# A Mamba block with an FP6 layer: the output add, the logarithm and the history copy moved, and the skip term as column-tiled matmuls

## The diff under test

Four things are edited. The add of the output projection (`add_out`) goes from the start of its slot on VectorE to behind the slot's first decay and two input adds. The logarithm of the second tile (`ln_delta(n, 1)`), its split on GpSimd and its store go one slot earlier. The copy of the convolution's history goes from GpSimd to a DMA. The skip term is made by sixteen matmuls, 32 output rows by 128 columns each, of the convolved `x` (before it is turned into rows) with diagonals of D, made once; `xc` gets a third buffer, since it is now read until the skip term is formed.

```diff
-    E_RING, SZ_RING, DEC_RING, RING = 6, 5, 6, 4
+    E_RING, SZ_RING, DEC_RING, XC_RING, RING = 6, 5, 6, 3, 4
 ...
+            def keep_history(n):                                   # SyncE's list
+                sp.wait_ge(conv_done, DT * (n + 1))
+                sp.dma_start(xi[:, :, 0:HIST], xi[:, :, WT:WT + HIST]).then_inc(hist_kept, 16)
 ...
-                n = window_at(s, 0)
+                n = window_at(s, -1)
                 if n is not None:
                     store_ln(n, 1)
+                n = window_at(s, -10)
+                if n is not None:
+                    if n + 1 < W:
+                        keep_history(n)
 ...
-            def keep_history(n):                                   # GpSimd's list
-                pool.wait_ge(conv_done, DT * (n + 1))
-                pool.tensor_copy(xi[:, :, 0:HIST], xi[:, :, WT:WT + HIST]).then_inc(hist_kept, 1)
-            def times_d(n, j):
-                done = NT * n + j
-                pool.wait_ge(xrow_copied, done + 1)
-                if n:
-                    pool.wait_ge(h_summed, Q * (4 * (done - NT) + 1))
-                if done == 0:
-                    pool.wait_ge(out_weights, 16 * 2)
-                pool.tensor_tensor(dx[:, j, :], xr_sb[:, j, :], d_rep[:, :], ALU.mult).then_inc(dx_ready, 1)
 ...
-                n = window_at(s, -5)
-                if n is not None:
-                    times_d(n, 0)
-                n = window_at(s, -3)
-                if n is not None:
-                    times_d(n, 1)
-                n = window_at(s, -10)
-                if n is not None:
-                    keep_history(n)
+                n = window_at(s, -2)
+                if n is not None:
+                    split_ln(n, 1)
                 n = window_at(s, 15)
                 if n is not None:
                     ln2(n)
-                n = window_at(s, -1)
-                if n is not None:
-                    split_ln(n, 1)
 ...
-                n = window_at(s, -1)                               # ScalarE's list
+                n = window_at(s, -2)
                 if n is not None:
                     ln_delta(n, 1)
 ...
-                    pe.wait_ge(dx_ready, tile + 1)                 # in sum_state
+                    if tile == 0:
+                        pe.wait_ge(d_ready, DT)
                     if tile:
                         pe.wait_ge(gated, tile)
                     else:
                         pe.wait_ge(w_ffn_copied, 1)
-                    pe.matmul(y_ps[:, :], perm[:, :, :].rearrange("p q c -> p (q c)"), dx[:, j, :],
-                              start=True, stop=False)
+                    for k in range(DT):
+                        for q in range(Q):
+                            last = pe.matmul(y_ps[BLK * q:BLK * (q + 1), k * P:(k + 1) * P],
+                                             xc[:, n % XC_RING, k, j * P:(j + 1) * P]
+                                             .rearrange("p (c q) -> p q c", q=Q)[:, q, :],
+                                             d_diag[:, k, :], start=(k == 0), stop=False)
+                    last.then_inc(skip_added, 1)
 ...
+                if s == -13:                                       # VectorE's list
+                    dve.wait_ge(out_weights, 16 * 2)
+                    for d in range(DT):
+                        dve.tensor_scalar(d_diag[:, d, :], ident[:, :], d_sb[:, d:d + 1], None, ALU.mult)\
+                            .then_inc(d_ready, 1)
 ...
-                n = window_at(s, 15)
-                if n is not None:
-                    add_out(n)
                 n = window_at(s, 16)
                 if n is not None:
                     ln2_b(n)
 ...
                     spread_bc(n)
+                n = window_at(s, 15)
+                if n is not None:
+                    add_out(n)
                 n = window_at(s, 4)
                 if n is not None:
                     gate(n, 0)
```

More of the change, by code:

```diff
@@ L68, in mamba_fp6_tower @@
         conv_b_sb = sb("conv_b_sb", [P, DT])
-        d_rep = sb("d_rep", [P, DI])
+        d_sb = sb("d_sb", [P, DT])
         parts_sb = sb("parts_sb", [96, 2 * DI + DM], bf16)
         ident = sb("ident", [P, P])
-        perm = sb("perm", [P, Q, BLK])
         sel_v = sb("sel_v", [ROWS_V, NS, B8], bf16)
@@ L82, in mamba_fp6_tower @@
         xi = sb("xi", [P, DT, HIST + WT])
-        xc = sb("xc", [P, 2, DT, WT])
+        xc = sb("xc", [P, XC_RING, DT, WT])
         sz = sb("sz", [P, SZ_RING, DI])
@@ L88, in mamba_fp6_tower @@
         xr_sb = sb("xr_sb", [P, NT, DI])
-        dx = sb("dx", [P, NT, DI])
+        d_diag = sb("d_diag", [P, DT, P])
         rt = sb("rt", [ROWS_V, RING, Q, DI], bf16)
@@ L192, in mamba_fp6_tower @@
         xrow_copied = sem("xrow_copied")
-        dx_ready = sem("dx_ready")
+        d_ready = sem("d_ready")
+        skip_added = sem("skip_added")
         v_ready = sem("v_ready")
@@ L224, in mamba_fp6_tower @@
         f_added = sem("f_added")
-        CONSTS = 5
+        CONSTS = 4
         STATES = 3
@@ L261, in _ @@
             sp.dma_start(w_bc_sb[:, :, :], w_bc).then_inc(bc_weights, 16)
-            for dst, src in ((w_out_sb[:, :, :], w_out), (d_rep[:, :], d_skip.broadcast_to([P, DI]))):
+            for dst, src in ((w_out_sb[:, :, :], w_out), (d_sb[:, :], d_skip)):
                 sp.dma_start(dst, src).then_inc(out_weights, 16)
@@ L332, in _ @@
             pool.memset(ident[:, :], 0.0).then_inc(filled, 1)
-            pool.memset(perm[:, :, :], 0.0).then_inc(filled, 1)
             pool.memset(neg_half[:, :], -0.5).then_inc(consts_ready, 1)
@@ L336, in _ @@
             pool.memset(stage, 0.0).then_inc(stage_cleared, 1)
-            pool.wait_ge(filled, 2)
+            pool.wait_ge(filled, 1)
             pool.affine_select(out=ident[:, :], in_=ident[:, :], compare_op=ALU.not_equal, fill=1.0, base=0,
                                pattern=[[-1, P]], channel_multiplier=1).then_inc(consts_ready, 1)
-            pool.affine_select(out=perm[:, :, :], in_=perm[:, :, :], compare_op=ALU.not_equal, fill=1.0, base=0,
-                               pattern=[[-1, Q], [-Q, BLK]], channel_multiplier=1).then_inc(consts_ready, 1)
             pool.memset(xi[:, :, 0:HIST], 0.0).then_inc(consts_ready, 1)
@@ L420, in set_up @@
                 pool.memset(one3[:, :], 0.0).then_inc(filled, 1)
-                pool.wait_ge(filled, 3)
+                pool.wait_ge(filled, 2)
                 for r in range(PARTS):
@@ L487, in copy_xi @@
                 if n:
-                    act.wait_ge(hist_kept, n)
+                    act.wait_ge(hist_kept, 16 * n)
                 else:
@@ L494, in last_tap @@
             def last_tap(n, d):
[L495 to L499, removed]
+                if n >= XC_RING and d == 0:
+                    act.wait_ge(u_ready, NT * (n - XC_RING + 1))
+                    act.wait_ge(bc_ready, n - XC_RING + 1)
+                    act.wait_ge(xrow_ready, NT * (n - XC_RING + 1))
+                    act.wait_ge(skip_added, NT * (n - XC_RING + 1))
+                act.activation(xc[:, n % XC_RING, d, :], pj[d // 2][:, (d % 2) * WT:(d % 2 + 1) * WT], ACT.Identity,
                                bias=conv_b_sb[:, d:d + 1], scale=conv_w_sb[:, d, TAPS - 1:TAPS]).then_inc(tap_done, 1)
@@ L510, in silu_x @@
                 act.wait_ge(conv_done, DT * (n + 1))
-                act.activation(xc[:, n % 2, :, :], xc[:, n % 2, :, :], ACT.Silu).then_inc(xc_ready, 1)
+                act.activation(xc[:, n % XC_RING, :, :], xc[:, n % XC_RING, :, :], ACT.Silu).then_inc(xc_ready, 1)
             def softplus(n, j):
@@ L538, in copy_rows @@
                     act.wait_ge(x_stored[j], 16 * n)
-                    act.wait_ge(dx_ready, tile - NT + 1)
                 act.copy(xr_sb[:, j, :], pj[2 if j == 0 else 0][:, :]).then_inc(xrow_copied, 1)
@@ L701, in project_u @@
                 for k in range(DT):
-                    last = pe.matmul(bank[:, :], xc[:, n % 2, k, j * P:(j + 1) * P], w_eff[:, k, :],
+                    last = pe.matmul(bank[:, :], xc[:, n % XC_RING, k, j * P:(j + 1) * P], w_eff[:, k, :],
                                      start=False, stop=(k == DT - 1))
@@ L716, in turn_rows @@
                 for k in range(DT):
-                    last = pe.transpose(bank[:, k * P:(k + 1) * P], xc[:, n % 2, k, j * P:(j + 1) * P], ident[:, :])
+                    last = pe.transpose(bank[:, k * P:(k + 1) * P], xc[:, n % XC_RING, k, j * P:(j + 1) * P], ident[:, :])
                 last.then_inc(xrow_ready, 1)
@@ L725, in project_bc @@
                     for k in range(DT):
-                        last = pe.matmul(pj[2][:, i * WT:(i + 1) * WT], w_bc_sb[:, k, i * P:(i + 1) * P], xc[:, n % 2, k, :],
+                        last = pe.matmul(pj[2][:, i * WT:(i + 1) * WT], w_bc_sb[:, k, i * P:(i + 1) * P], xc[:, n % XC_RING, k, :],
                                          start=(k == 0), stop=(k == DT - 1))
@@ L885, in convolve @@
```

(6 more changed lines are left out.)

## The computation

```python
h = embedding[ids]
xz = layernorm(h) @ W_in;  x, z = split(xz)
x = silu(conv_b + sum(x shifted by k, times conv_w[:, k]))      # causal, 4 taps
delta, B, C = split(x @ W_xproj)
delta = softplus(delta @ W_dt + b_dt);  A = -exp(A_log)
for each token:                                                   # the recurrence
    state = exp(delta * A) * state + B * x
    y = sum(state * C over the 16 states) + x * D                 # x * D is the skip term
h = h + (y * silu(z)) @ W_out
h = h + fp6_quantized(layernorm(h)) @ fp6_quantized(W_ffn).T + bias
```

## Where the time went without the edit

| what | value |
|---|---|
| time, median of 3 runs | 2191.33 us (2188.05 to 2195.82) |
| profiled execution | 2195.24 us, span 2193.4 us |
| granted TensorE clock, mean | 0.851 |
| busy: TensorE matmul | 1699.3 us, 77% |
| busy: VectorE | 1927.9 us, 88% |
| busy: ScalarE | 1510.6 us, 69% |
| busy: GpSimd | 726.5 us, 33% |
| matmul with the permutation (line 638), one tile in the timeline | 1.02 us |

### Its profile

One profiled execution on the slowest core, in us unless ns is written; L12 is line 12 of the kernel. 1 busy time (PEld: TensorE's weight loads), 2 busy tenths in 40 slices (PEclk: granted clock), 3 DMA queues, 4 the chain that ended last, 5 costly groups with the idle time before them and its releaser, 6 DMA issues.

```text
span 2193.4 us, 24806 instructions
## 1 busy us (share of the span) xinstructions
PE 1699.3 (77%) x7460; PEld 815.7 (37%) x7460; DVE 1927.9 (88%) x2928; ACT 1510.6 (69%) x1894; POOL 726.5 (33%) x602
## 2 busy tenths in 40 slices
PE   6777788877887877787877887877887877778764
PEld 3333343433443433343433343443343433334222
DVE  4698899999899899999988989889999999998884
ACT  3687677677777677777667777677777677777650
POOL 4332324333223333233433233333233433232311
PEclk9888889888888888888988888888888888898766
DMA  4676676666666666667666666666666666667650
GB/s 116 170 181 161 157 179 163 172 166 158 160 178 166 162 174 156 164 169 176 171 168 151 163 162 175 162 167 156 162 168 177 173 173 153 167 161 183 167 147 15
DMA packets 92691, 353.58 MB, mean 161 GB/s; under 512 B 9387, under 2 KB 43898, under 8 KB 59408
## 3 DMA queue, kind: packets, MB, share of 16 engines
q1 hardware_dynamic: 89488, 349.90, 63.3%
q0 software_dynamic: 3072, 2.10, 0.5%
HBM read 307.14 MB, written 50.33 MB: 163 GB/s over the span
## 4 chain that ended last, share of the span: by engine, by line
DVE 48%; PE 23%; issue 10%; DMA 8%; ACT 8%; SPq 1%; POOL 1%; DVEq 0%; POOLq 0%; ACTq 0%
DVE g_ps L927 18%; DVE h L941 15%; PE pj L760 7%; DMA rt<-ln_rows 7%; DVE xc L886 5%; PE v_ps L624 4%; PE pj L702 3%; ACT dec L471 2%; PE pj L726 2%; PE y_ps L643 2%; PE pj L683 2%; DVE st L859 2%; ACT L588 1%; DVE dl L896 1%; DVE x L866 1%
## 5 line engine op out<-in xcount | busy, mean ns | idle before, releaser
L941 DVE SCALAR_TENSOR_TENSOR h<-xr,bs,g_ps 128x512 f32<-128x512 f32 x1024 | 719.9, 745 | 18.2
L471 ACT ACTIVATE dec<-v_ps 128x1024 f32<-128x1024 f32 x512 | 523.3, 1022 | 274.3 <-PE v_ps L624 273.9
L927 DVE TENSOR_TENSOR g_ps<-dec,h 128x1024 f32<-128x1024 f32 x512 | 657.8, 1285 | 33.2 <-ACT dec L475 7.8
L624 PE MATMUL v_ps<-rt,sel_v 72*128 72x512 bf16 x1024 | 355.4, 433 | 248.0 <-ACT dec L471 191.4
L475 ACT ACTIVATE dec<-dec 128x1024 f32<-128x1024 f32 x512 | 539.0, 1053 | 0.0
L643 PE MATMUL y_ps<-h,cw 128*32 128x512 f32 x2048 | 314.3, 689 | 173.5 <-DVE h L941 173.3
L624 PEld LDWEIGHTS v_ps<-rt,sel_v 72*128 72x128 bf16 x1024 | 67.9, 100 | 621.6 <-issue 509.7
L702 PE MATMUL pj<-w_eff,xc 128*128 128x512 f32 x512 | 247.1, 628 | 0.0
L371 POOL TENSOR_TENSOR ve<-mv,ln_eps 128x2 f32<-128x2 f32 x32 | 33.7, 1053 | 516.3 <-DVE mv L862 516.3
L886 DVE SCALAR_TENSOR_TENSOR xc<-xi,conv_w_sb,xc 128x256 f32<-128x256 f32 x384 | 188.4, 558 | 0.0
L396 POOL TENSOR_TENSOR dx<-xr_sb,d_rep 128x512 f32<-128x512 f32 x64 | 90.2, 1410 | 291.8 <-PE y_ps L643 291.0
(11 more groups left out here) (104 smaller groups left out, 2069.0 us busy)
## 6 DMA issues: line engine op xcount, KB each, us to landing
xr<-x_rows SPq DMA_DIRECT2D x256, 1024.0 KB, 7.2
ln_rows<-ln_parts SPq DMA_DIRECT2D x64, 384.0 KB, 8.0
rt<-ln_rows SPq DMA_DIRECT2D x256, 96.0 KB
x_rows<-xr_sb SPq DMA_DIRECT2D x64, 256.0 KB, 7.4
out<-e SPq DMA_DIRECT2D x64, 128.0 KB
w_in_sb<-in_w_in SPq DMA_DIRECT2D x1, 1024.0 KB, 4.8
xr<-in_w_xd_t SPq DMA_DIRECT2D x1, 1024.0 KB, 7.7
xr<-in_w_dt SPq DMA_DIRECT2D x1, 1024.0 KB, 10.1
```

The lines of the kernel that those rows point to most:

```text
L471: act.activation(dec[:, p % DEC_RING, :, :], v_ps[:, :, :], ACT.Exp).then_inc(v_taken, 1)
L624: last = pe.matmul(v_ps[:, i, :], sel_v[:, :, :].rearrange("p n b -> p (n b)"), rt[:, s % RING, 2 * k + i, :], start=True, stop=True)
L927: dve.tensor_tensor(g_ps[:, :, :], dec[:, p % DEC_RING, :, :], h[:, s % HALF, 2 * k:2 * k + 2, :], ALU.mult)\
L941: dve.scalar_tensor_tensor(out=h[:, hf, q, :], in0=xr[:, s % RING, q, :], scalar=bs[:, n % 2, step, q:q + 1], in1=g_ps[:, q % 2, :], op0=A ...
```

## Expected

The prediction took VectorE to bound the stage, busy 1927.9 of 2193.4 us. It summed 2191 - 100 (stall) - 14 (GpSimd's relief) + 10 (TensorE's added work) to about 2087 us, range 2048 to 2150.

## Measured

New time over old: 0.9594, so faster.

The kernel after takes 2103.72 us (median of 4 runs, 2096.66 to 2109.93), against 2192.93 us for the kernel before on the same occasion: a ratio of 0.9594, 95% interval 0.9558 to 0.9631, or 89 us less. The forecast was 2087 us, range 2048 to 2150.

The account below looks back on a forecast made before the run.

Parts of the forecast that it names:

- GpSimd's relief: GpSimd loses its products with D; every second of the 64 costs VectorE 0.45 us, so 14 us less.
- the 10 us charged for TensorE: Added time for the skip term's sixteen small matmuls: some 64 us of TensorE work, mostly unseen, charged as 10 us.
- The stall would lose about 100 us: VectorE's wait before the output projection's add, 114.3 us in 32 windows, would lose about 100 us.
- The term of the add's place: The output projection's add moves behind one decay product and two input adds on VectorE: 2.78 us a window.
- The logarithms would bring the projection 1.15 us earlier in each window: ScalarE's two second-tile logarithms, one slot earlier, free 1.15 us before the exponential that lets TensorE reach the output projection.
- TensorE's waits for the gathered logarithms: Later waits that the earlier split and store of the second tile's logarithm would relieve; counted as nothing.
- TensorE's small matmuls would cost about 2 us a tile and 10 us of the time: Skip term on TensorE: sixteen 128-column matmuls, about 2 us a tile for the 1.02 us dropped; 10 us charged.
- the bound by columns: Lower estimate for a tile's sixteen skip-term matmuls on TensorE, from half the columns: 0.98 us.
- the one by passes: Upper estimate for a tile's sixteen skip-term matmuls on TensorE, from twice the passes: 3.9 us.
- The way to a slower kernel: Small matmuls cost 3.9 us a tile, delaying exponents and projection: 72 us more, 2263 us; chance of slower 0.06.

## Afterwards

### Why the prediction was right, and where its steps failed

**The main cause.** The 89 us have two main sources. Moving the add of the output projection behind a decay product and two input adds cuts VectorE's stall in front of it: done alone it takes the stall from 114.3 to 41.5 us and the time from 2195.29 to 2119.98 us, 75 us. Taking the skip term from GpSimd relieves VectorE: with the other three moves in place the kernel took 2171.21 us with the product on GpSimd and 2103.72 us without it, 67 us. Against them stands a loss inside the same change: with the history copy gone from GpSimd's list the split of the logarithm runs beside the convolution. Put back ahead of the split, the copy makes the full change 2067.60 us, 36 us faster than it was measured (40 us faster than with the copy behind the split). So the sources don't simply add up: on top of the moved add, the other three parts together bring 16 us (2119.98 to 2103.72 us).

Forecast were 2087 us, 16 us less than the 2103.72 us measured. In the profiled executions the stall was overrated by 23 us and GpSimd's relief by 11; against them, the 10 us charged for TensorE didn't come, and 13 us of smaller idle times went that the sum left out. That makes 11 us; the rest lies between the profiled executions and the medians. That the total came so near is in part luck: a relief far larger than forecast and a loss that was not forecast nearly cancelled in VectorE's busy time.

**The stall would lose about 100 us: right mechanism, too large.** It lost 77.4 us. The term of the add's place, 2.78 us for each of 32 windows or 89 us, measured 72.8 us when the add moved alone. Counted from the input add at which the chain to the projection starts, VectorE came to the output add 2.50 us later in the mean (9.40 in place of 6.90 us), and the projection let it start 0.23 us later (10.70 in place of 10.47 us).

**The logarithms would bring the projection 1.15 us earlier in each window: wrong.** Moved alone they took the stall from 114.3 to 109.0 us, 5 us and not 37. The chain of waits of the kernel before showed them directly ahead of the exponential, and the prediction took the last piece of the chain for the only one. Beside it runs another path: VectorE's last input add of the slot, the sum over states, exponents, one exponential, exponents. In the kernel before its exponents were ready only 0.60 us ahead of the exponential (mean of 32 windows), so no more than that could come free; with the logarithms moved alone 0.08 us are left. Of these 0.52 us, 0.28 were lost again in the projection, whose 16 passes took 5.58 in place of 5.30 us at a mean granted clock of 0.66 in place of 0.69. In the window of the kernel after that was looked at, the other path is the whole chain. The move did pay elsewhere: alone it saved 20 us, part of it in other idle times of VectorE. TensorE's waits for the gathered logarithms, which the prediction expected to ease, hardly changed: 103.8 us ahead of weight loads and 54.1 us ahead of matmuls before, 112.4 and 46.9 us with it. With the add moved alone the split ran beside the layernorm and lengthened its 64 instructions from 443 to 716 ns; with the logarithms moved as well they are back at 407 ns.

**GpSimd's relief would be worth 14 us: the size was wrong, twice.** The prediction charged 0.45 us for every second product with D, from one decay product that took 1.73 us, 14 us in all. For the decay products that was near: with only the skip term changed they lost 12.1 us of busy time. It missed the convolution, whose steps fell from 558 to 477 ns there, 32.0 us. VectorE's busy time fell by 43.2 us, three times the estimate. And it treated GpSimd's remaining work as if it stayed in place: the waits that the history copy imposed on it were not looked at. In the full change the split came to stand where the product had been, and the page shows the same busy time as before, 1925.2 against 1927.9 us.

**A saving on VectorE is not yet a saving in time.** With only the skip term changed, 43.2 us of busy time went and 30.5 us came back as a longer stall (144.8 us): the time fell by 13 us. VectorE got ahead of a path that goes through ScalarE and TensorE and did not get faster. With the add, the logarithms and the history copy moved first, taking the product off GpSimd was worth 67 us, 50.7 of them in VectorE's busy time and 16.8 in the stall. The prediction added its terms as if independent; they depend on each other. How much of the 67 us needs the earlier add and how much the earlier logarithms, no kernel separates.

**TensorE's small matmuls would cost about 2 us a tile and 10 us of the time: too cautious.** Both levels of the clock show in the timeline of the kernel after (start us, us, 32 passes of 128 columns).

```profile
1208.95 1.94 PE L624 MATMUL y_ps<-d_diag,xc 128*32 128x128 f32 x32
...
1236.63 1.11 PE L624 MATMUL y_ps<-d_diag,xc 128*32 128x128 f32 x32
```

Near the bound by columns (0.98 us) when the clock is high, far from the one by passes (3.9 us). From first start to last end the 64 groups sum to 81.4 us, against 88.4 us for the 64 matmuls with the permutation in the kernel before. The clock differs between the two; with the other three parts of the change in place the permutation took 74.0 us. So the small matmuls cost TensorE some 7 us where 64 were counted. The way to a slower kernel, 3.9 us a tile, did not come about.

### What to carry to other kernels

A wait in an in-order list can hold back more than its own work: before taking an instruction off an engine, look at what stood behind it in the list, when that will now run, and which instructions of the neighbour engine it will meet. When busy time does not change although work was removed, look for two effects of opposite sign before concluding that there is none; the mean of a group beside the same group undisturbed tells them apart. And look first at the instruction that waits: in this kernel 30.5 of 43.2 us of relief ahead of the stall came back in the stall while the add stood at its old place.

### What the runs showed of the hardware

Which VectorE instructions GpSimd lengthens is sharp. In the kernel before, the 319 convolution steps (two operands from SBUF) that no large GpSimd product or subtraction (128 by 512) touches take 0.474 us on average, and the 54 that one covers for more than 70% take 1.07 us, up to 1.56 us. GpSimd's small arithmetic on 128 by 2 elements does not lengthen them (0.48 us at most). The input add (one operand from SBUF, one from PSUM) takes 0.745 us with and without such a neighbour, never over 0.75 us. The Trainium skill, page "SBUF — State Buffer", section "Who interferes with whom", says that a VectorE instruction with two SBUF inputs contends with a GpSimd instruction that reads SBUF, and that one with at most one SBUF input, outside the 2-port modes, does not. The two groups agree with it.

It also matters which of the two began first. In the kernel before, the 31 convolution steps during which a product with D began took 0.48 us, as if alone; the 33 that began while one ran took 1.45 us on average. The decay product reads two operands from SBUF as well, and those during which a product of GpSimd's quantization (L400, L405) began took 1.21 to 1.23 us, the undisturbed time, while the GpSimd product took 1.94 to 1.96 us, against 1.05 us for the few that met neither a decay product nor a convolution step. So the one that begins second is the one that is lengthened. From the timeline of the kernel after:

```profile
1203.13 1.21 DVE L916 TENSOR_TENSOR g_ps<-dec,h 128x1024 f32<-128x1024 f32 x1
1203.30 1.94 POOL L392 TENSOR_TENSOR v<-x,inv 128x512 f32<-128x512 f32 x1 [2.57 <-DVE inv L959]
```

An instruction with a single SBUF tensor operand can suffer too: the layernorm's subtract-and-scale, 128 by 256, takes 407 ns on average in the kernel after, where the split doesn't touch it, and 716 ns beside the split, with the add moved alone. The same section names `tensor_scalar` among the operations that can enter a 2-port mode and then contend; the lengthening agrees, but which mode it ran in no trace here shows.

TensorE's granted clock rose on average from 0.851 before to 0.894 after and 0.901 with the copy ahead of the split. At the output projection it did not: there its mean over the 32 windows is 0.69, 0.68 and 0.63, and the 16 passes take 5.30, 5.43 and 5.79 us. In the window looked at in the kernel after, TensorE had been idle for 4.50 us shortly ahead of it, and the passes took 6.21 us; at the full clock they take 3.62 us.
